# Self-attention value mixing: four full-height products on a block-diagonal operand instead of sixteen quadrant products

### What does this kernel compute?

```python
SEQ, BATCH, HIDDEN = (512, 1, 1024)
NUM_HEADS, NUM_KV_HEADS, HEAD_DIM = (32, 8, 128)
...
scores = jnp.einsum('bhsd,bhtd->bhst', q, k) * scale
causal = jnp.tril(jnp.ones((S, S), dtype=bool))
scores = jnp.where(causal, scores, jnp.finfo(scores.dtype).min)
attn = jax.nn.softmax(scores, axis=-1)
out = jnp.einsum('bhst,bhtd->bhsd', attn, v)
out = out.transpose(2, 0, 1, 3).reshape(S, B, NUM_HEADS * HEAD_DIM)
return jnp.einsum('sbe,he->sbh', out, weight_proj)
...
x = x + _L0_attn_ref(_layernorm(x, axis=-1), L0_attn_weight_qkv, L0_attn_weight_proj)
```

### What was edited?

The transposed probabilities of quadrant q go, by four VectorE transposes of 32 rows, to the diagonal position of a wider operand that is zeroed once. A tile's mixing is then one product over all 128 rows with 512 columns, into one PSUM bank per tile (two banks in turn) instead of four banks per quadrant. Mixing, high and low halves and the first projections are put tile by tile between the units: tile 0 ahead of unit 3, tile 1 behind it, the projection of tile 0 ahead of unit 4.

```diff
-        probsT = sb("sa_probsT", [P, BLK, QW])
+        diag = sb("sa_diag", [P, BLK, QUADS, QW])
...
-        oh = sb("sa_oh", [P, TILES, QPG * P], F32R)
-        ol = sb("sa_ol", [P, TILES, QPG * P], F32R)
+        oh = sb("sa_oh", [P, 2, QPG * P], F32R)
+        ol = sb("sa_ol", [P, 2, QPG * P], F32R)
...
+            nc.gpsimd.memset(diag[:], 0.0).then_inc(diag_zeroed, 1)
...
-                def mix_values():
-
+                def mix_values(t):
                     if not s.attn:
                         return
-                    pe.wait_ge(v_copied, n + (2 if s.proj else 1))
-                    pe.wait_ge(probsT_ready, m + 1)
-                    pe.wait_ge(o_split, m * QUADS + QUADS)
-                    for t in range(TILES):
-                        heads = slice(t * QPG, (t + 1) * QPG)
-                        for q in range(QUADS):
-                            rows = slice(q * QW, (q + 1) * QW)
-                            ins = nc.tensor.matmul(turn_ps[q][:, t * P:(t + 1) * P], v[rows, mp, t],
-                                                   probsT[rows, heads].rearrange("p h n -> p (h n)"),
-                                                   start=True, stop=True)
-                    ins.then_inc(o_done, 1)
+                    if t == 0:
+                        pe.wait_ge(v_copied, n + 1)
+                        pe.wait_ge(diag_ready, m * QUADS + QUADS)
+                    pe.wait_ge(o_split, m * TILES + (t + 1))
+                    heads = slice(t * QPG, (t + 1) * QPG)
+                    nc.tensor.matmul(o_ps[t % 2][:], v[:, mp, t], diag[:, heads].rearrange("p h q n -> p (h q n)"),
+                                     start=True, stop=True).then_inc(o_done, 1)
 
                 def project(t):
                     if not s.attn:
                         return
                     if t == 0:
                         pe.wait_ge(p_split, m * QPG + 2 * QPG)
-                        pe.wait_ge(o_split, m * QUADS + 2 * QUADS)
+                    pe.wait_ge(o_split, m * TILES + (t + 3))
...
                 turn_v()
+                mix_values(0)
                 unit(3)
-                mix_values()
+                mix_values(1)
+                project(0)
                 unit(4)
-                project(0)
+                mix_values(2)
                 project(1)
+                mix_values(3)
                 unit(5)
...
-                def high_o(q):
+                def high_o(t):
                     if not s.attn:
                         return
-                    act.wait_ge(o_done, m + 2)
-                    nc.scalar.activation(quad_part(oh, q), quad_bank(q), ACT.Copy).then_inc(o_hi, 1)
+                    act.wait_ge(o_done, m * TILES + (t + 2))
+                    nc.scalar.activation(oh[:, t % 2], o_ps[t % 2][:], ACT.Copy).then_inc(o_hi, 1)
...
                 copy_v()
+                high_o(0)
                 copy_unit(3)
-                for q in range(QUADS):
-                    high_o(q)
+                high_o(1)
...
+                high_o(2)
+                high_o(3)
                 copy_unit(5)
...
-                    dve.wait_ge(o_done, m + 1)
-                    nc.vector.transpose(probsT[:].rearrange("p k n -> p (k n)"),
-                                        probs[:].rearrange("p k n -> p (k n)")).then_inc(probsT_ready, 1)
-
-                def low_o(q):
-                    dve.wait_ge(o_hi, m * QUADS + (q + 1))
-                    nc.vector.tensor_tensor(quad_part(ol, q), quad_bank(q), f32(quad_part(oh, q)), ALU.subtract
+                    dve.wait_ge(diag_zeroed, 1)
+                    dve.wait_ge(o_done, m * TILES + 1)
+                    for q in range(QUADS):
+                        rows = slice(q * QW, (q + 1) * QW)
+                        nc.vector.transpose(diag[rows, :, q], probs[rows]).then_inc(diag_ready, 1)
+
+                def low_o(t):
+                    dve.wait_ge(o_hi, m * TILES + (t + 1))
+                    nc.vector.tensor_tensor(ol[:, t % 2], o_ps[t % 2][:], f32(oh[:, t % 2]), ALU.subtract
                                             ).then_inc(o_split, 1)
...
-                for q in range(QUADS):
-                    low_o(q)
+                low_o(0)
                 next_moments(0)
+                low_o(1)
                 next_moments(1)
                 add_projected(0)
                 next_moments(2)
                 next_moments(3)
+                low_o(2)
                 add_projected(1)
+                low_o(3)
```

More of the change, by code:

```diff
@@ L395, in self_attention_phase @@
         TURNED, TOPPED, SUMMED, INVERTED, SCALED = range(1, 6)
-        probsT_ready = sem("sa_probsT_ready")
+        diag_ready = sem("sa_diag_ready")
+        diag_zeroed = sem("sa_diag_zeroed")
         o_done = sem("sa_o_done")
@@ L411, in self_attention_phase @@
         FOLDS = 3 * CH
[L414 to L419, removed]
         def tile_number(s, i):
@@ L663, in project @@
                         ins = three_passes(nc, pr_ps[half][:],
-                                           [(oh[:, t, h * P:(h + 1) * P], ol[:, t, h * P:(h + 1) * P],
+                                           [(oh[:, t % 2, h * P:(h + 1) * P], ol[:, t % 2, h * P:(h + 1) * P],
                                              ph[:, h, cols], pl[:, h, cols]) for h in range(QPG)])
@@ L672, in step @@
                 turn_v()
+                mix_values(0)
                 unit(3)
-                mix_values()
+                mix_values(1)
+                project(0)
                 unit(4)
-                project(0)
+                mix_values(2)
                 project(1)
+                mix_values(3)
                 unit(5)
                 if s.norm:
-                    pe.wait_ge(o_split, m * QUADS + 2 * QUADS)
+                    pe.wait_ge(o_split, m * TILES + (TILES + 2))
                     pe.wait_ge(v_copied, n + 2)
@@ L794, in _ @@
             dve.sem_inc(v_copied, 1)
-            dve.sem_inc(o_split, QUADS)
+            dve.sem_inc(o_split, 2)
             dve.sem_inc(pr_free, 2)
```

### What does the profiler show before the change?

The page is one execution under the profiler, slowest core; times in us unless marked ns, Lnnn a source line. Parts: engine busy times, 40 slices in busy tenths (PEclk is TensorE's granted clock), DMA queues, the critical chain, the costliest instruction groups (busy, mean ns, idle before and its releaser), DMA issues. The chain is left out here.

```text
span 3352.1 us, 48808 instructions
## 1 busy us (share of the span) xinstructions
PE 3207.4 (96%) x18212; PEld 2580.7 (77%) x18212; DVE 1410.9 (42%) x2264; ACT 1210.5 (36%) x2433; POOL 1641.5 (49%) x1032
## 2 busy tenths in 40 slices
PE   7999999999999999999999969999999999998999
PEld 6777777778777777788888747777777777776787
DVE  3232242222242223233232235676666666664453
ACT  3233242232232322333333225565555555552100
POOL 4767667677676676765445333333333333331000
PEclk9999999999999999999999979999999999998999
DMA  5333344333344433435445256768768777765142
GB/s 190 101 119 114 124 138 146 119 114 105 126 131 147 131 103 116 144 101 201 150 133 162 93 208 213 230 200 256 219 204 254 232 211 246 236 189 206 66 143 76
DMA packets 176885, 536.23 MB, mean 160 GB/s; under 512 B 21704, under 2 KB 21832, under 8 KB 176728
## 3 DMA queue, kind: packets, MB, share of 16 engines
q1 hardware_dynamic: 174424, 525.65, 49.4%
q10 hardware_dynamic: 2304, 8.39, 0.6%
HBM read 433.29 MB, written 100.66 MB: 159 GB/s over the span
## 5 line engine op out<-in xcount | busy, mean ns | idle before, releaser
L53 PE MATMUL sa_u<-sa_ln_xh,sa_wh 128*128 128x512 f32 x1536 | 610.0, 397 | 38.0 <-POOL sa_wl L513 33.6
L54 PE MATMUL sa_u<-sa_ln_xl,sa_wh 128*128 128x512 f32 x1536 | 599.8, 390 | 0.0
L55 PE MATMUL sa_u<-sa_ln_xh,sa_wl 128*128 128x512 f32 x1536 | 599.1, 390 | 0.0
L513 POOL TENSOR_TENSOR sa_wl<-sa_wraw,sa_wh 128x1024 fp32r<-128x1024 f32 x192 | 459.9, 2400 | 170.3 <-ACT sa_wh L701 170.3
L563 POOL TENSOR_TENSOR sa_pl<-sa_praw,sa_ph 128x1024 fp32r<-128x1024 f32 x128 | 320.8, 2536 | 430.0 <-ACT sa_ph L755 430.0
L1163 POOL TENSOR_TENSOR ca_probs<-ca_probs,ca_inv 128x512 f32<-128x512 f32 x256 | 266.8, 1051 | 538.2 <-DVE ca_inv L1530 538.1
L850 DVE TENSOR_TENSOR sa_acc<-sa_pr,sa_acc 128x512 f32<-128x512 f32 x256 | 176.9, 691 | 774.5 <-PE sa_pr L55 774.5
L53 PE MATMUL sa_pr<-sa_ph,sa_oh 128*128 128x512 f32 x1024 | 403.0, 394 | 4.7 <-POOL sa_pl L563 4.4
L54 PE MATMUL sa_pr<-sa_pl,sa_oh 128*128 128x512 f32 x1024 | 404.2, 395 | 0.0
L55 PE MATMUL sa_pr<-sa_ph,sa_ol 128*128 128x512 f32 x1024 | 398.8, 389 | 0.0
L53 PEld LDWEIGHTS sa_u<-sa_ln_xh,sa_wh 128*128 128x128 f32 x1536 | 289.0, 188 | 114.2 <-POOL sa_wl L513 44.2
(11 more groups left out here) (215 smaller groups left out, 5778.8 us busy)
## 6 DMA issues: line engine op xcount, KB each, us to landing
sa_wraw<-in_wqkv SPq DMA_DIRECT2D x192, 512.0 KB, 3.7
sa_praw<-in_wproj SPq DMA_DIRECT2D x128, 512.0 KB, 3.7
three_wh<-w_folded_hi SPq DMA_DIRECT2D x96, 512.0 KB, 5.8
three_wl<-w_folded_lo SPq DMA_DIRECT2D x96, 512.0 KB, 6.8
ca_kstack<-k_parts SPq DMA_DIRECT2D x192, 128.0 KB, 3.4
ca_qstack<-q_parts SPq DMA_DIRECT2D x96, 256.0 KB, 5.4
ca_owraw<-in_wo SPq DMA_DIRECT2D x32, 512.0 KB, 3.8
sa_raw<-in_w_turned SPq DMA_DIRECT2D x24, 512.0 KB, 6.5
```

Of the source, the lines that this page charges most:

```text
L53: nc.tensor.matmul(out, ah, bh, start=(first and i == 0), stop=False)
L54: nc.tensor.matmul(out, ah, bl, start=False, stop=False)
L55: ins = nc.tensor.matmul(out, al, bh, start=False, stop=(last and i == len(parts) - 1))
L513: nc.gpsimd.tensor_tensor(wl[:, u % 3], wraw[:, u % 3], f32(wh[:, u % 3]), ALU.subtract).then_inc(w_split, 1)
```

### How long did it take before?

| | |
|---|---|
| time, median of 3 | 3346.93 us (3344.76 to 3353.8) |
| the profiled execution | 3353.8 us, span 3352.1 us |
| TensorE busy | 3207.4 us (96%) |
| VectorE busy | 1410.9 us (42%) |
| ScalarE busy | 1210.5 us (36%) |
| GpSimd busy | 1641.5 us (49%) |
| mean granted TensorE clock | 0.985 |

### What was predicted before the run?

The prediction took TensorE to bound self-attention: +99 us for mixing less 33 us of removed waits gave +66 us, about 3412 us. It forecast 3411 us, range 3375 to 3438 us, with slower at 0.91.

### Faster or slower?

Change in run time: +0.9%.

The change made the kernel slower by 0.9%: 3376.49 us (median of 4, 3374.02 to 3378.15) beside 3347.08 us (median of 4, 3344.76 to 3353.8), +29.4 us, ratio 1.009 with a 95% interval of 1.0078 to 1.0102. The forecast had been 3411 us, +64 us. The profiled execution of after took 3373.98 us.

A forecast was written before the change was run, and what follows sets the result against it.

The forecast's parts named there:

- That TensorE's added time lengthens the run: In self-attention, projections issue passes without gaps except at unit 4, so nearly all TensorE time added to a step lengthens the run.
- The price of one new product, 0.86 us: In mixing, at 0.11 us for 128 columns, a record takes 0.43 us and a product 0.86 us, 3.4 us a step.
- The price of mixing as a whole: Over 32 steps, mixing on TensorE goes from 1.1 to 4.2 us a step: +99 us.
- 0.2 us for each entering and leaving of plain float32: Around each new mixing product on TensorE, changing into and out of float32 costs 0.2 us, four times a step.
- The old mixing was taken at 1.1 us: Sixteen small products, four row groups side by side, cost TensorE about 1.1 us a step with the change of kind of work.
- The wait given back, 33 us: The first output projection (5.5 us) now stands ahead of unit 4, so its wait for GpSimd's low half should go: -33 us.
- The sum: Whole kernel: mixing's added time less the removed wait gives +66 us, about 3412 us.
- VectorE, ScalarE and buffers: Copies and subtractions hide behind a unit or projection; quadrant transposes cost VectorE about 2 us more, in idle time; no stall.

### Why the direction was right and the size wrong

**The main cause.** The kernel became 29.4 us slower, 3376.49 us beside 3347.08 us, because TensorE bounds this phase and the change gives it more to do than the waits that it removes give back. A full-height product of 512 columns in plain float32 takes 0.86 us, four of them 3.44 us a step, and three quarters of what they multiply are zeros. The sixteen small products that they replace ran four at a time on separate row groups and took 1.30 us. With the new product form put alone into the kernel before, and the order of work left as it was, the kernel took 3388.9 us beside 3349.67 us, while the changed kernel took 3376.49 us.

In the words of the Trainium skill, page "TensorEngine Tiling (Array Packing)", section "Tiling Modes", tiles "operate independently" and can load weights and multiply in parallel. The trace agrees: before, the four row groups start within 0.02 us of each other (749.73 to 749.75 us in the step shown). The Trainium skill, page "FP8 and Floating Point Precision", section "TensorE Precision Notes", says that true float32 takes four passes through the array. The trace agrees roughly: 0.86 us for 512 columns, 3.7 times the 0.23 us of one fp32r pass.

**That TensorE's added time lengthens the run: right.** With every mixing product issued twice, two products cost 1.71 us in place of 0.86 us, and the kernel went from 3376.49 to 3480.86 us.

**The price of one new product, 0.86 us: right.** It had been worked out from the 0.11 us that 128 columns take in the old products; the changed kernel shows 0.86 us.

**The price of mixing as a whole: the step that failed.** The prediction put +99 us on it (4.2 us a step after, 1.1 us before, 32 steps). The traces show +68 us: 3.44 us after, 1.30 us before. Two terms were off, both to the same side:
- 0.2 us for each entering and leaving of plain float32, four times a step, 24 us in all. This was read from the old mixing, where the first product came 0.32 us after a pass instead of 0.23 us, and the second pass behind it 0.34 us after the first. It isn't there: a full-height float32 product starts 0.23 us behind the fp32r pass, and costs 0.86 us alone, twice that when doubled, and 3.43 us for four in a row. The 0.34 us stood behind a wait, and a pass behind a wait has it without any 32-row product ahead: with unit 4 put back directly behind mixing in the changed kernel, the second pass comes 0.33 us after the first. What the extra time around the old mixing goes with is the 32 rows, not the number format, and short full-height work alone does not bring it: four full-height transposes of 128 columns between the same passes cost 0.44 us, no more than their columns, when nothing is waited for. The Trainium skill, page "TensorEngine Tiling (Array Packing)", section "Tiling Modes", says that changing the tiling mode drains TensorE; that the extra time appears around the 32-row products and not around full-height ones agrees with it.
- The old mixing was taken at 1.1 us and cost 1.30 us (1.29 us with the wait removed): 6 us in all. Its columns need only 8 x 0.11 = 0.88 us; the other 0.4 us are the two changes, which the prediction had counted in part.

**The wait given back, 33 us: the direction was right, the size and the place in part.** The page before shows 33.6 us of idle time for GpSimd's low halves, and the page after none. The prediction put all of it ahead of unit 4; 3.1 us of it stand ahead of unit 3. And the idle time is not the whole wait. Read from the distances between the passes and summed over all steps (each stretch with the old mixing less 1.30 us, each with the transposes of v less 0.44 us), TensorE lost 32.2 us ahead of unit 4 and 9.9 us ahead of unit 3, 42 us together: in most steps unit 3 waited 0.26 us, hidden under the record of the last transpose of v, and started 0.05 us behind GpSimd's low half. The changed kernel fills both waits. The 9 us that the prediction left out here again make the change cheaper than forecast.

With GpSimd's low half of unit 4 made earlier and nothing else changed, the kernel before took 3321.58 us, 28.1 us less, with 3.2 us of a new wait ahead of the output projection in it; with unit 4 put back directly behind mixing in the changed kernel it took 3404.36 us, 27.9 us more. But the wait ahead of unit 4 is not what the new order is worth. With the new form in the old place, mixing lasts so long that GpSimd is ready when it ends, and that wait is gone without any reordering. The same 1.5 us of a step can be filled with other work or with waste; in both cases the profile shows the wait gone. The new order added 12.4 us to this, about 10 us of them from the wait ahead of unit 3, where it puts the mixing of tile 0.

**The sum.** In a step of the kernel before with a wait of 1.49 us ahead of unit 4 and 0.26 us ahead of unit 3: +3.44 - 1.30 - 0.26 - 1.49 = +0.39 us, and the step went from 59.39 to 59.78 us. Where unit 4 didn't wait, unit 3 waited 0.71 us (0.44 us of it shown as idle): +3.44 - 1.30 - 0.71 = +1.43 us, and the step went from 58.34 to 59.77 us. Over 32 steps mixing adds 68 us and removed waits take off 42 us, which makes +26 us; in the traces self-attention ends 25.0 us later. Of the 40 us between this and the forecast's +66 us, 31 us are the price of mixing and 9 us the waits. The medians differ by 29.4 us and the two profiled spans by 20.1 us. The profiled execution of before was the slowest of its four, and the phases behind self-attention, which the change doesn't touch, took 4.8 us longer in it than in the one of after. What makes these phases differ from run to run stays open. The mean granted clock of TensorE was 0.985 before and 0.987 after, so the slowdown is not one of the clock.

**VectorE, ScalarE and buffers: right but for the last step.** Four transposes of 32 rows took 2.90 us in place of one of 0.71 us, and VectorE's busy time rose from 1410.9 to 1481.6 us. In the steps with a projection beside them this never held TensorE up. In the last step, where there is none, TensorE stood idle for 10.58 us ahead of mixing instead of 8.39 us; its first product starts at 1957.84 us, right behind VectorE's four transposes. The gap behind that mixing shrank in return, from 4.41 to 0.52 us.

```profile
1954.84 2.90 DVE L835 STREAM_TRANSPOSE sa_diag<-sa_probs 32x512 f32<-32x512 f32 x4
1957.84 3.75 PE L641 MATMUL sa_o<-sa_diag,sa_v 128*128 128x512 f32 x4 [10.58 <-issue]
```

### What carries over to other kernels?

Padding a block-diagonal operand with zeros to fill the array is paid for in columns: compare it with small products that run side by side on row groups, inclusive of the time for entering and leaving them. When a wait stands behind the work that grows, price both together from the distance between the untouched neighbours, since the wait shrinks by what the work grows and is not earned by the reordering. A wait of a few tenths of a microsecond can show no idle time at all: compare the stretch with one in which the awaited engine was early, as here 0.70 us with 0.44 us, and look whether the start follows the other engine's end at a fixed distance. Before a wait is answered by moving work of the engine that waits, look whether the engine that is late can do its pieces in another order: here one moved line on GpSimd made the kernel before 0.8% faster.

### What did the runs show of the hardware that was not expected?

- fp32r passes and full-height plain float32 products follow each other at no extra cost: 0.23 us from pass to product, 0.86 us in all for 512 columns, whether alone, doubled (1.71 us) or four in a row (3.43 us).
- Sixteen 32-row products with 0.88 us of columns cost 1.30 us between full-height ones, so going to row groups and back costs about 0.4 us. Four full-height transposes of 128 columns cost 0.44 us in the same surroundings, with nothing extra.
- A transpose of 32 rows by 512 on VectorE takes as long as one of 128 rows by 512: 2.90 us for four in a row, 0.71 us for one.
- A unit that waits for GpSimd's weight half starts about 0.05 us behind the end of GpSimd's record, whether the profile shows idle time ahead of it (1.07 us at 710.75) or none (at 744.07).
